# Cross-attention with a mixture of experts on one core: q and k pieces built a batch ahead, shift pieces on GpSimd, and maxima by two instructions for the two query tiles

## The chip, the cores and the metric

The program runs on one core of a Trainium2 chip. The time is device microseconds (us) of one execution. A core has five engines that run their own instruction streams and meet at semaphores: PE (TensorE, matrix products), DVE (VectorE), ACT (ScalarE), POOL (GpSimd) and SP (which issues transfers here). A smaller time is better.

## What is computed

Eight batches of 256 tokens with 128 features. First a cross-attention with 16 heads of 8 features, causal, with a linear position bias per head, then a mixture of 16 experts with two chosen per token.

```
x = x + tanh(g_xattn[0]) * attention(layernorm(x), ctx, ctx)
  scores = q k^T / sqrt(8) + slope[head] * (s - t), masked where s > t
  out    = softmax(scores) v
x = x + tanh(g_ffn[0]) * (routed experts + shared experts)(layernorm(x))
```

## The kernel before

**Tiling.** A batch has two tiles of 128 tokens and four units of four heads each, so the attention has 32 units (b, j), j from 0 to 3. Everything an engine does for a unit stands in a function body(b) of that engine, in a fixed order; there is no scheduler. A unit takes several steps on several engines, and each engine works on different units in one iteration:

- **Operands.** LayerNorm on DVE gives `qhat`. To keep fp32 accuracy with bf16 products, q and k are each cut into three bf16 pieces (high, middle, low), laid out in rows of `qcat` and `kcat`. POOL does this: for half a batch (two units) of q or of k four instructions, a copy of the high piece into three places (L383), a subtraction (L389), a copy of the middle piece into two places (L383), and a subtraction (L393). DVE first copies the context into `kin`, and into `vcat` for v.
- **transposed(b+1 unit ahead), L1043.** PE transposes the pieces of the next unit into `bank_t`; ACT copies them to `qkT` (L908).
- **scores(b, j, a), L1030, L1055, L1059.** For each pair of heads a = 0, 1, PE writes masks and scores into `bank_s`, of which there is one: it holds for two heads 128 columns for query tile 0 and 256 columns for query tile 1.
- **maximum, L552.** One DVE reduction over 128x768 scores gives six values for a pair of heads: for each head one maximum for tile 0, and two for tile 1, one for each block of 128 keys. After both pairs, merge_maxima (L559) joins the two of tile 1 by a minimum of the negated values.
- **shift pieces, L763 and L774.** DVE writes the negated maximum as two bf16 pieces into two rows of `qcat`, so that the next product subtracts it.
- **second, L1069.** PE transposes `qcat` again, now with the shift rows, into `bank_t2`; DVE copies that to `q2T` (second_q, L548).
- **scores_t, L1030, L1081, L1085.** PE computes the shifted scores again, transposed, into `bank_st`, of which there is one; ACT takes the exponential (L914).
- **values, L1096 and L1100**, PE, into `bank_av`; ACT copies that to `avT` (L920); **outputs, L1110**, PE transposes back into `bank_ot`; DVE divides by the sums (L771, L777) and adds to x (L787).

PE in iteration (b, j) does, in this order: scores of unit j, pair 0; second of unit j-1; scores_t of unit j-2, pair 0; transposed of unit j+1; outputs of unit j-4; scores of unit j, pair 1; scores_t of unit j-2, pair 1; values of unit j-3. DVE does: maximum pair 0; q2T copy of j-1; pieces of the next batch's LayerNorm and copies; maximum pair 1, the join, the first shift piece; reciprocal; the second shift piece; the division; the addition to x.

Batch 0, batch 7 and the drain (called b = 8) are written out; batches 1 to 6 are a hardware loop of three rounds over two batches. In batch 7 and the drain the second LayerNorm begins: DVE takes statistics, POOL a power (L436) and a normalisation of two instructions per batch (L443, L446), and PE transposes tokens (tokens_t, L1129) for the router. POOL there also computes the low parts of the expert weights, `w13l` (low_weights, L421). The experts follow from L1250 on, and the change doesn't touch them.

On PE the iteration reads:

```
if exists(b):
    scores(b, j, 0)
if exists(pb):
    second(pb, pj)
if exists(eb):
    scores_t(eb, ej, 0)
...
if exists(b):
    scores(b, j, 1)
```

## Time and profile before

| | |
|---|---|
| median of 3 runs | 275.2 us (275.08 to 275.42) |
| the profiled execution | 275.54 us, of which 273.7 us are the span from the first to the last instruction |
| mean granted TensorE clock | 0.981 |
| busy share of the span | PE 88%, DVE 83%, ACT 57%, POOL 47% |
| first scores to the last batch's start | 14.46 to 125.47 us |
| first expert product (L1250) | 164.48 us |

A busy share is a mean over stages with different limits, so the stages are looked at one by one. PE's matrix products are pipelined, and their recorded durations overlap: the time one takes from PE is the distance from its start to the next start.

### The profile page before, as it was taken

The numbers are of one execution on the slowest core, as the hardware profiler recorded it, in microseconds if no ns is written. First come the engines' busy times: TensorE is split into PE (matmuls) and PEld (weight loads), VectorE is DVE, ScalarE is ACT, GpSimd is POOL, SyncE is SP. The second block draws the span as 40 slices with busy tenths as digits, with TensorE's granted clock in tenths as the row PEclk, the third lists the DMA queues.
The fourth block names the chain that finished last, engine by engine and source line by source line (L and its number), as shares of the span: only waits on it lengthen the run. The fifth ranks groups of instructions, "written<-read, shape, count | busy, mean of one in ns | idle before, by whom it ended". The sixth has DMA issues, their size and how long they took to land.

```text
span 273.7 us, 8792 instructions
## 1 busy us (share of the span) xinstructions
PE 241.3 (88%) x2772; PEld 174.5 (64%) x2776; DVE 226.6 (83%) x751; ACT 157.1 (57%) x303; POOL 129.6 (47%) x228
## 2 busy tenths in 40 slices
PE   8497988888899889989696889999999999999994
PEld 3244555555555555645454537888979897989892
DVE  4668899899999899999978789979797887979642
ACT  1133766676676677758676636465555465646552
POOL 1736436552653545354756712535453444445351
PEclk9889999999999999999869999999999999999999
DMA  7990000000000000000000000000000000000000
GB/s 218 269 225 2 5 2 4 2 1 2 0 0 0 0 0 0 0 0 0 2 0 4 2 0 1 4 1 19 2 22 0 19 0 19 0 19 19 0 22 19
DMA packets 12562, 6.20 MB, mean 23 GB/s; under 512 B 4521, under 2 KB 12284, under 8 KB 12540
## 3 DMA queue, kind: packets, MB, share of 16 engines
q1 hardware_dynamic: 12246, 5.48, 8.2%
q10 hardware_dynamic: 294, 0.44, 0.5%
q8 instruction: 12, 0.20, 0.3%
q14 instruction: 10, 0.08, 0.1%
HBM read 4.87 MB, written 1.05 MB: 22 GB/s over the span
## 4 chain that ended last, share of the span: by engine, by line
DVE 49%; PE 25%; issue 15%; POOL 3%; DVEq 3%; ACT 2%; DMA 1%; POOLq 0%; SPq 0%; ACTq 0%
DVE negmax L552 12%; DVE negmax L559 4%; PE bank_av L1272 4%; DVE q2T L548 3%; DVE u L879 3%; DVE qcat L774 2%; PE bank_t L1043 2%; DVE choice L714 2%; PE bank_av L1155 2%; DVE qcat L763 2%; PE bank_t L1250 2%; DVE choice L726 2%; PE bank_t L1069 2%; PE bank_s L1030 1%; DMA cs<-ctx_in 1%
## 5 line engine op out<-in xcount | busy, mean ns | idle before, releaser
L914 ACT ACTIVATE prob<-bank_st 128x768 f32<-128x768 f32 x64 | 52.4, 818 | 42.1 <-PE bank_st L1085 42.1
L483 POOL TENSOR_TENSOR hid<-u,spreadc 128x256 f32<-128x256 f32 x64 | 47.1, 740 | 60.6 <-DVE u L879 45.3
L552 DVE TENSOR_REDUCE negmax<-bank_s 128x6 f32<-128x768 f32 x64 | 60.7, 948 | 7.1 <-PE bank_s L1059 6.3
L1272 PE MATMUL bank_av<-hid,w 128*128 128x256 f32 x144 | 45.0, 395 | 0.8 <-POOL hid L483 0.2
L995 ACT ACTIVATE s<-bank_t,bcol 128x256 f32<-128x256 f32 x48 | 22.8, 475 | 31.8 <-PE bank_t L1252 31.8
L908 ACT COPY qkT<-bank_t 128x1024 bf16<-128x1024 bf16 x32 | 32.2, 1007 | 9.4 <-PE bank_t L1043 9.2
L879 DVE SCALAR_TENSOR_TENSOR u<-bank_t,bcol,s 128x256 f32<-128x256 f32 x48 | 23.1, 481 | 14.3 <-ACT s L995 14.1
L1250 PE MATMUL bank_t<-xTh,w13h 128*128 (+1 forms) x96 | 34.2, 356 | 0.3 <-ACT spreadc L1009 0.2
L1252 PE MATMUL bank_t<-xTh,w13l 128*128 (+1 forms) x96 | 27.1, 282 | 0.0
L1251 PE MATMUL bank_t<-xTl,w13h 128*128 (+1 forms) x96 | 26.9, 281 | 0.0
L1069 PE MATMUL bank_t<-identb,qcat 128*128 128x128 bf16 x128 | 13.0, 226 | 14.4 <-DVE qcat L774 14.0
L1272 PEld LDWEIGHTS bank_av<-hid,w 128*128 128x128 f32 x144 | 21.8, 188 | 4.1 <-POOL hid L483 3.0
L383 POOL TENSOR_SCALAR qcat<-qhat 128x384 bf16<-128x384 f32 x16 | 8.3, 516 | 28.7 <-DVE qhat L533 14.8
L1030 PE MATMUL bank_s<-maskb 64*128 64x128 bf16 x256 | 18.6, 224 | 3.2 <-DVE negmax L552 1.9
L1069 PEld LDWEIGHTS bank_t<-identb,qcat 128*128 128x128 bf16 x128 | 7.5, 99 | 21.5 <-DVE qcat L774 19.9
L1096 PE MATMUL bank_av<-prob,vcat 128*32 128x256 f32 x256 | 20.9, 399 | 0.0
L1043 PE MATMUL bank_t<-identb,qcat 128*128 128x128 bf16 x128 | 16.9, 227 | 3.9 <-POOL qcat L393 3.9
L1030 PEld LDWEIGHTS bank_s<-maskb 64*128 64x128 bf16 x256 | 7.6, 94 | 19.3 <-DVE negmax L552 12.7
L1250 PEld LDWEIGHTS bank_t<-xTh,w13h 128*128 128x128 f32 x96 | 18.1, 189 | 2.5 <-issue 0.9
L1030 PE MATMUL bank_st<-maskb 64*128 64x128 bf16 x256 | 18.4, 222 | 0.7 <-ACT prob L914 0.6
L1155 PE MATMUL bank_av<-warm 128*128 128x512 bf16 x57 | 17.7, 440 | 1.5 <-DVE warm L491 1.2
L1251 PEld LDWEIGHTS bank_t<-xTl,w13h 128*128 128x128 f32 x96 | 18.1, 189 | 0.9
(154 smaller groups left out, 653.0 us busy)
## 6 DMA issues: line engine op xcount, KB each, us to landing
w<-We_in SPq DMA_DIRECT2D x3, 512.0 KB, 5.5
y_out<-outb SPq DMA_DIRECT2D x8, 128.0 KB, 1.8
xs<-x_in SPq DMA_DIRECT2D x1, 896.0 KB, 7.2
cs<-ctx_in SPq DMA_DIRECT2D x1, 896.0 KB, 9.7
spreadf<-spread_in SPq DMA_DIRECT2D x1, 512.0 KB
maskf<-masks_in ACTq DMA_DIRECT2D x1, 320.0 KB, 4.0
w<-ws_in SPq DMA_DIRECT2D x3, 64.0 KB, 4.1
xs<-x_in SPq DMA_DIRECT2D x1, 128.0 KB, 2.9
```

The costliest lines, as they stand in the source:

```text
L483: g.tensor_tensor(hid[:, slot, :], u[:, slot, :], spreadc[:, slot, :], ALU.mult).then_inc(hid_done, 1)
L552: v.tensor_reduce(negmax[:, j % 2, 2 * a:2 * a + 2, :], bank_s[:, :, 0:3 * P].rearrange("p h (n s) -> p h n s", s=P), AX_X, ALU.max, negat ...
L879: v.scalar_tensor_tensor(target[:, k % SLOTS, :], ps_h[k % SLOTS][:, SEQ:2 * SEQ], bcol[:, CH + k:CH + k + 1], s1[:, k % SLOTS, :], ALU.ad ...
L908: s.copy(qkT[:, j, :, :], ps_t).then_inc(qk_ready, 1)
L914: s.activation(prob[:, j % 2, 2 * a:2 * a + 2, :], bank_st[:, :, 0:3 * P], ACT.Exp).then_inc(exp_done, 1)
L1030: mm(blocks, spread[rows, :], edge[rows, :].unsqueeze(1).to_broadcast([ROWS, 2, ROWS]), start=part == 0, stop=False, skip_group_check=True)
L1069: last = transpose(ps_t2[:, a, t * P:(t + 1) * P], qcat[:, half, t, first + 2 * a:first + 2 * a + 2, :] .rearrange("p h r -> p (h r)"), id ...
L1155: mm(bank_av[:, 0, :], warm[:, 0:P], warm[:, :], start=True, stop=True)
L1250: mm(target, w13h[:, m, k, :], xTh[:, tokens], start=True, stop=False, skip_group_check=True)
L1251: mm(target, w13h[:, m, k, :], xTl[:, tokens], start=False, stop=False, skip_group_check=True)
L1252: last = mm(target, w13l[:, m, k, :], xTh[:, tokens], start=False, stop=True, skip_group_check=True)
L1272: last = mm(ps_y, w2[:, k, :], hid[:, k % SLOTS, :], start=k == 0, stop=k == RCH, skip_group_check=True)
```

## The change

- **Maxima.** One reduction over 768 scores becomes two, one over the 2x128 scores of query tile 0 and one over the 2x256 of tile 1. The joining minimum goes.
- **Shift pieces.** From batch 1 on POOL writes them (a function shift, with a copy and a subtraction on 128x8), one iteration later. In batch 0 DVE still does.
- **second** moves on PE, from behind the scores of pair 0 to behind scores_t of pair 1, ahead of values. The q2T copy on DVE moves behind maximum pair 1.
- **Pieces.** q and k are built a whole batch at a time, in instructions on twice the elements, into buffers that alternate by batch. Half of such a build (two instructions) stands in one iteration. k is built straight from the context, so `kin` goes; v is copied by ACT once a batch (make_v), so DVE's two copies go. For batch 0 DVE builds q, while POOL builds k.
- **Statistics** of the first LayerNorm are taken two batches ahead, in iteration j = 2, and the power in j = 3.
- **Outputs.** `bank_ot` takes two units; DVE divides and scales once for two units, and POOL adds to x (residual).
- **Second LayerNorm.** POOL takes the powers and normalisations of batches 0 to 2 within batch 7. The low expert weights go from POOL to DVE, in six parts in batches 3 to 5; ACT rounds the weights in batch 2 instead of batch 7. DVE clears `cT` in batch 1 instead of before the attention.
- **Loop.** The attention is written out for all batches.
- ACT instead of DVE converts the masks; five idle products of batch 0 that keep PE busy become two.

The diff, cut to its core:

```
+                n = 3 * b
+                if half == 0:
+                    copy(high, v).then_inc(step, 1)
+                    pool.wait_ge(step, n + 1)
+                    g.tensor_tensor(rest[:, :, :], v, rows[:, :, high[0], :], ALU.subtract).then_inc(step, 1)
+                else:
+                    pool.wait_ge(step, n + 2).then_inc(pool_passed, 1)
+                    copy(middle, rest[:, :, :]).then_inc(step, 1)
+                    pool.wait_ge(step, n + 3)
+                    g.tensor_tensor(rows[:, :, low, :], rest[:, :, :], rows[:, :, middle[0], :],
+                                    ALU.subtract).then_inc(built, 1)
...
+            def shift(b, j):
+
+                n, odd = UPB * b + j, b % 2
+                both = negmax[:, j % 2, :, 0:TPB].rearrange("p h n -> p n h")
+                row_hi, row_lo = [qcat[:, odd, :, HPU * j:HPU * (j + 1), R_MAX + part] for part in range(2)]
+                pool.wait_ge(max_done, 2 * n + 2)
+                g.tensor_scalar(row_hi, both, 1.0, 1.0, ALU.mult, ALU.mult).then_inc(chi_done, 1)
+                pool.wait_ge(chi_done, n + 1)
+                g.tensor_tensor(row_lo, both, row_hi, ALU.subtract).then_inc(c_ready, 1)
...
+            def residual(b, pair):
+                m = 2 * b + pair
+                pool.wait_ge(o_read, m + 1)
+                columns = slice(pair * 2 * HPU * DH, (pair + 1) * 2 * HPU * DH)
+                rows = xs[:, tiles(b), columns].rearrange("p n (u c) -> p u n c", u=2)
+                g.tensor_tensor(rows, onorm[:, pair, :, :].rearrange("p (u n) c -> p u n c", u=2), rows,
+                                ALU.add).then_inc(x1_ready, 1)
+
             pool.wait_ge(half_set, 1)
-            build_k(0, 0)
             power(0)
-            build_q(0, 0)
-            build_k(0, 1)
-
-            def low_weights(m):
-                pool.wait_ge(w_hi, m + 1)
-                g.tensor_tensor(w13l[:, m, :, :], w13[:, m, :, :], w13h[:, m, :, :].bitcast(F32),
-                                ALU.subtract).then_inc(w_ready, 1)
+            pool.wait_ge(c0_in, 16)
+            pool.wait_ge(krows_set, 1)
+            build_k(0, 0, 0)
+            build_k(0, 0, 1)
+            first_v()
+            power(1)
+            build_k(1, 1, 0)
+            build_k(1, 1, 1)
...
+            def body(b, odd):
                 for j in range(UPB):
-                    if j == 0 and exists(b):
-                        build_q(b, 1)
-                        if exists(b + 1):
-                            power(b + 1)
-                    if j == 1 and exists(b + 1):
-                        build_k(b + 1, 0)
-                    if j == 2 and exists(b + 1):
-                        build_q(b + 1, 0)
-                    if j == 3 and exists(b + 1):
-                        build_k(b + 1, 1)
-
-            batches(pool, body)
-
-
-            for group in range(len(STAT_GROUPS) - 1):
+                    sb, sj = back(b, j, 1, UPB)
+                    if sb > 0:
+                        shift(sb, sj)
+                    if j == 0 and 0 < b < B - 1:
+                        build_k(b + 1, 1 - odd, 1)
+                    if j in (1, 2) and exists(b + 1):
+                        build_q(b + 1, 1 - odd, j - 1)
+                    if j == 3 and exists(b + 2):
+                        build_k(b + 2, odd, 0)
+                        power(b + 2)
+                    if j % 2 == 1 and exists(b - 1):
+                        residual(b - 1, j // 2)
+                    if b == B - 1 and j > 0:
+                        power2(j - 1)
+                        normalise(j - 1)
+
+            for b in range(B):
+                body(b, b % 2)
+
+            shift(B - 1, UPB - 1)
+            for group in range(3, len(STAT_GROUPS) - 1):
                 power2(group)
                 normalise(group)
-                if group in (0, 2):
-                    low_weights(group // 2)
+                if group in (3, 4):
+                    residual(B - 1, group - 3)
...
             def maximum(b, j, a):
-                dve.wait_ge(s_done, 2 * (UPB * b + j) + a + 1)
-                v.tensor_reduce(negmax[:, j % 2, 2 * a:2 * a + 2, :], bank_s[:, :, 0:3 * P].rearrange(
-                    "p h (n s) -> p h n s", s=P), AX_X, ALU.max, negate=True).then_inc(max_done, 1)
-
-            def merge_maxima(b, j):
-
-                dve.wait_ge(max_done, 2 * (UPB * b + j) + 2)
-                late = negmax[:, j % 2, :, 1:TPB + 1]
-                v.tensor_tensor(late[:, :, 0], late[:, :, 0], late[:, :, 1], ALU.min).then_inc(merge_done, 1)
+                n = UPB * b + j
+                dve.wait_ge(s_done, 2 * n + a + 1)
+                if a == 0:
+                    wait(dve, c_ready, n - 1)
+                pair = negmax[:, j % 2, 2 * a:2 * a + 2, :]
+                v.tensor_reduce(pair[:, :, 0], bank_s[:, :, 0:P], AX_X, ALU.max, negate=True)
+                v.tensor_reduce(pair[:, :, 1], bank_s[:, :, P:3 * P], AX_X, ALU.max, negate=True).then_inc(max_done, 1)
...
+            def low_weights(part):
+
+                m, third = part // 3, part % 3
+                dve.wait_ge(w_hi, m + 1)
+                chunks = slice(third * CH // 3, (third + 1) * CH // 3)
+                last = v.tensor_tensor(w13l[:, m, chunks, :], w13[:, m, chunks, :], w13h[:, m, chunks, :].bitcast(F32),
+                                       ALU.subtract)
+                if third == 2:
+                    last.then_inc(w_ready, 1)
...
+            def body(b, odd):
                 for j in range(UPB):
                     pb, pj = back(b, j, 1, UPB)
                     ob, oj = back(b, j, 4, UPB)
-                    on = UPB * ob + oj
-                    o = bank_ot[:, 0, 0:SEQ].rearrange("p (n h w) -> p n h w", n=TPB, w=QUAD)
+                    m = 2 * ob + oj // 2
+                    o = bank_ot[:, 0, :].rearrange("p (n h w) -> p n h w", n=2 * TPB, w=QUAD)
                     if exists(b):
                         maximum(b, j, 0)
-                    if j == 1 and exists(b + 1):
-                        variance(b + 1)
+                    if j == 0 and exists(b + 1):
+                        make_qhat(b + 1)
+                    if j == 2 and exists(b + 2):
+                        tile_stats(b + 2, 0)
+                        tile_stats(b + 2, 1)
+                        merge_stats(b + 2)
+                        variance(b + 2)
+                    if exists(ob) and oj % 2:
+                        dve.wait_ge(ot_done, UPB * ob + oj + 1)
+                        v.reciprocal(rsum[:, :, :], o[:, :, :, DH]).then_inc(recip_done, 1)
+                        dve.wait_ge(recip_done, m + 1)
+                        wait(dve, x1_ready, m - 1)
+                        if m == 0:
+                            dve.wait_ge(tg_ready, 1)
+                        v.scalar_tensor_tensor(onorm[:, oj // 2, :, :].rearrange("p n (h d) -> p (n h) d", d=DH),
+                                               o[:, :, :, 0:DH].rearrange("p n h d -> p (n h) d"), tg[:, 0:1],
+                                               rsum[:, :, :].rearrange("p n h -> p (n h)").unsqueeze(2).to_broadcast(
+                                                   [P, 2 * TPB * HPU, DH]), ALU.mult, ALU.mult).then_inc(o_read, 1)
+                    if b == B - 1:
+                        tile_stats_2(j)
+                    if exists(b):
+                        maximum(b, j, 1)
                     if exists(pb):
                         second_q(pb, pj)
...
-                    if exists(b):
-                        maximum(b, j, 1)
-                        row_hi, row_lo = shift_rows(j)
-                        merge_maxima(b, j)
-                        dve.wait_ge(merge_done, UPB * b + j + 1)
+                    if b == 0:
+                        row_hi, row_lo = shift_rows(j, odd)
+                        dve.wait_ge(max_done, 2 * j + 2)
                         v.tensor_copy(row_hi, maxima(j)).then_inc(chi_done, 1)
-
-                    if isinstance(b, int) and b == B:
+                        dve.wait_ge(chi_done, j + 1)
+                        v.tensor_tensor(row_lo, maxima(j), row_hi, ALU.subtract).then_inc(c_ready, 1)
+                    if b == 1:
+                        padding(j)
+                    if 3 <= b < 6 and j % 2:
+                        low_weights(2 * (b - 3) + j // 2)
...
                     if exists(b):
                         scores(b, j, 0)
-                    if exists(pb):
-                        second(pb, pj)
                     if exists(eb):
...
-                        keep_warm(5)
+                        keep_warm(2)
                     if exists(eb):
                         scores_t(eb, ej, 1)
+                    if exists(pb):
+                        second(pb, pj, odd if j > 0 else 1 - odd)
                     if exists(ab):
-                        values(ab, aj)
+                        if ab == 0 and aj == 0:
+                            pe.wait_ge(ones_v_set, 1)
+                        values(ab, aj, odd if j == UPB - 1 else 1 - odd)
```

PE, one iteration inside a batch (here of batch 7, which is written out in both): before, second (L1069) stands behind the scores of pair 0.

```order
L1030 MATMUL bank_s<-maskb 128x2x64 x4
L1055 MATMUL bank_s<-qkT 128x128 x2
L1059 MATMUL bank_s<-qkT 128x256 x2
L1069 MATMUL bank_t<-identb,qcat 128x128 x4
L1030 MATMUL bank_st<-maskb 128x2x64 x4
L1081 MATMUL bank_st<-q2T,qkT 128x256 x2
L1085 MATMUL bank_st<-q2T,qkT 128x128 x2
```

In the changed kernel the same iteration (L1084, L1109, L1113 are the scores, L1135 and L1139 scores_t, L1097 transposed, L1165 outputs, L1123 second, L1150 and L1154 values):

```order
L1084 MATMUL bank_s<-maskb 128x2x64 x4
L1109 MATMUL bank_s<-qkT 128x128 x2
L1113 MATMUL bank_s<-qkT 128x256 x2
L1084 MATMUL bank_st<-maskb 128x2x64 x4
L1135 MATMUL bank_st<-q2T,qkT 128x256 x2
L1139 MATMUL bank_st<-q2T,qkT 128x128 x2
L1123 MATMUL bank_t<-identb,qcat 128x128 x4
L1150 MATMUL bank_av<-prob,vcat 32x256 x4
L1154 MATMUL bank_av<-prob,vcat 32x128 x4
```

The four transposes of second moved down by the work of two scores_t, transposed, outputs and a scores.

DVE, the second part of an iteration j = 1 in a middle batch before, from the maximum of pair 1 on (L559 is the join, L763 and L774 the shift pieces, L787 the addition to x; rows for registers stand between):

```order
L552 TENSOR_REDUCE negmax<-bank_s 128x6
L559 TENSOR_TENSOR negmax<-negmax 128x4
L762 REGISTER_ALU
L763 CAST qcat<-negmax 128x2x4
L771 RECIPROCAL rsum<-bank_ot 128x8
L774 TENSOR_TENSOR qcat<-negmax,qcat 128x2x4
L777 TENSOR_TENSOR onorm<-bank_ot,rsum 128x64
L787 ISA
L787 SCALAR_TENSOR_TENSOR xs<-onorm,tg,xs 128x2x32
```

The whole iteration j = 1 in the changed kernel (L593 and L594 are the two reductions, L805 and L810 the division of two units, L585 the q2T copy):

```order
L593 TENSOR_REDUCE negmax<-bank_s 128x2
L594 TENSOR_REDUCE negmax<-bank_s 128x2
L805 RECIPROCAL rsum<-bank_ot 128x16
L810 SCALAR_TENSOR_TENSOR onorm<-bank_ot,tg,rsum 128x128
L593 TENSOR_REDUCE negmax<-bank_s 128x2
L594 TENSOR_REDUCE negmax<-bank_s 128x2
L585 COPY q2T<-bank_t 128x512
```

The join, both shift pieces and the addition have gone from behind the maximum, each maximum is two instructions, the division has moved ahead of the second one, and the q2T copy stands last.

POOL at the end of the attention, in the changed kernel (L424 and L426 are the last shift, L443 residual, L469 the power, L476 and L479 the normalisation):

```order
L443 TENSOR_TENSOR xs<-onorm,xs 128x2x2x32 [waits o_read,xh_ready]
L469 TENSOR_TENSOR rstd<-var,minus_half 128x4 [waits var2_ready]
L476 TENSOR_TENSOR centred<-xs,mv 128x256 [waits rstd2_ready]
L479 TENSOR_TENSOR xh<-centred,rstd 128x256 [waits centred_done]
L476 TENSOR_TENSOR centred<-xs,mv 128x256 [waits xh_ready]
L479 TENSOR_TENSOR xh<-centred,rstd 128x256 [waits centred_done]
L443 TENSOR_TENSOR xs<-onorm,xs 128x2x2x32 [waits o_read,xh_ready]
L469 TENSOR_TENSOR rstd<-var,minus_half 128x2 [waits var2_ready]
L476 TENSOR_TENSOR centred<-xs,mv 128x256 [waits rstd2_ready]
L479 TENSOR_TENSOR xh<-centred,rstd 128x256 [waits centred_done]
```

Before, no addition to x stood in this queue:

```order
L436 TENSOR_TENSOR rstd<-var,minus_half 128x4 [waits var2_ready,xh_ready]
L443 TENSOR_TENSOR centred<-xs,mv 128x256 [waits rstd2_ready]
L446 TENSOR_TENSOR xh<-centred,rstd 128x256 [waits centred_done]
L443 TENSOR_TENSOR centred<-xs,mv 128x256 [waits xh_ready]
L446 TENSOR_TENSOR xh<-centred,rstd 128x256 [waits centred_done]
L436 TENSOR_TENSOR rstd<-var,minus_half 128x2 [waits var2_ready,xh_ready]
L443 TENSOR_TENSOR centred<-xs,mv 128x256 [waits rstd2_ready]
L446 TENSOR_TENSOR xh<-centred,rstd 128x256 [waits centred_done]
```

The normalisation of batches 4 and 5 now stands behind the first half of batch 7's addition to x, and that of batch 6 behind the second half.

## Rows read from the trace of the kernel before

**Rows 1.** Stages: length, busy time of each engine (instructions), clock.
```profile
14.40:30.05 15.65, 13.55 (x174) 7.52 (x176) 12.76 (x31) 6.68 (x8) 7.26 (x16) 0.97 0.45 89
30.05:125.45 95.40, 84.17 (x1492) 52.74 (x1489) 88.70 (x273) 65.59 (x98) 47.09 (x102) 1.00 0.00 1
125.45:144.50 19.05, 16.11 (x240) 9.91 (x240) 16.86 (x56) 13.36 (x20) 11.33 (x15) 0.82 0.01 2
144.50:164.40 19.90, 15.76 (x156) 8.54 (x153) 16.57 (x75) 10.03 (x23) 10.01 (x14) 1.00 0.01 1
```

**Rows 2.** Waits, batches 1 to 6: total, times, longest.
```profile
PEld bank_t L1069 <- DVE qcat L774: 13.2, 21, 0.8
PEld bank_s L1030 <- DVE negmax L552: 12.7, 47, 0.5
```

**Rows 3.** DVE groups, batches 1 to 6: busy us, mean ns, idle before.
```profile
L552 DVE TENSOR_REDUCE negmax<-bank_s 128x6 f32<-128x768 f32 x48 | 45.5, 947 | 1.9 <-PE bank_s L1059 1.3 <-issue 0.6
...
L774 DVE TENSOR_TENSOR qcat<-negmax,qcat 128x8 bf16<-128x8 f32 x24 | 6.7, 281 | 0.0
L787 DVE SCALAR_TENSOR_TENSOR xs<-onorm,tg,xs 128x64 f32 x23 | 6.7, 289 | 3.1 <-DVE onorm L777 2.0
L559 DVE TENSOR_TENSOR negmax<-negmax 128x4 f32<-128x4 f32 x24 | 6.3, 261 | 0.8
...
L763 DVE CAST qcat<-negmax 128x8 bf16<-128x8 f32 x24 | 4.5, 186 | 0.8
```

**Rows 4.** Timeline of PE, one iteration of batch 7: start, length.
```profile
129.71 0.40 PE L1069 MATMUL bank_t<-identb,qcat 128*128 128x128 bf16 x4
130.04 0.29 PE L1030 MATMUL bank_st<-maskb 64*128 64x128 bf16 x4
...
131.20 0.29 PE L1030 MATMUL bank_s<-maskb 64*128 64x128 bf16 x4
...
131.49 0.28 PE L1030 MATMUL bank_st<-maskb 64*128 64x128 bf16 x4
...
132.80 0.29 PE L1030 MATMUL bank_s<-maskb 64*128 64x128 bf16 x4
...
135.58 0.61 PE L1069 MATMUL bank_t<-identb,qcat 128*128 128x128 bf16 x4 [2.32 <-DVE qcat L774]
```

**Rows 5.** Timeline of DVE, batch 7, the same stretch.
```profile
131.70 0.96 DVE L552 TENSOR_REDUCE negmax<-bank_s 128x6 f32<-128x768 f32 x1
132.69 2.38 DVE L559 TENSOR_TENSOR negmax<-negmax 128x4 f32<-128x4 f32 x1
```

**Rows 6.** Timeline of POOL, batch 7.
```profile
131.04 0.62 POOL L443 TENSOR_TENSOR centred<-xs,mv 128x256 f32<-128x256 f32 x1
...
132.43 2.62 POOL L421 TENSOR_TENSOR w13l<-w,w13h 128x1152 fp32r<-128x1152 f32 x1
```

**Rows 7.** POOL groups, batches 1 to 6.
```profile
L383 POOL TENSOR_SCALAR kcat<-kin 128x384 bf16<-128x384 f32 x12 | 6.1, 512 | 0.0
...
L389 POOL TENSOR_TENSOR krest<-kin,kcat 128x128 f32<-128x128 f32 x12 | 5.2, 430 | 1.0
...
L411 POOL TENSOR_TENSOR rstd<-var,minus_half 128x2 f32<-128x2 f32 x6 | 4.2, 708 | 15.3 <-DVE var L527 15.3
```

**Rows 8.** Timeline of all engines, the start.
```profile
4.54 0.17 DVE L527 TENSOR_SCALAR var<-mv 128x2 f32<-128x2 f32 x1
...
8.06 0.72 POOL L411 TENSOR_TENSOR rstd<-var,minus_half 128x2 f32<-128x2 f32 x1
...
11.91 0.27 PE L1043 MATMUL bank_t<-identb,qcat 128*128 128x128 bf16 x2 [3.93 <-POOL qcat L393]
...
15.30 0.96 DVE L552 TENSOR_REDUCE negmax<-bank_s 128x6 f32<-128x768 f32 x1 [1.94 <-PE bank_s L1059]
```

**Rows 9.** Timeline of PE, the drain.
```profile
146.52 0.40 PE L1069 MATMUL bank_t<-identb,qcat 128*128 128x128 bf16 x4 [1.70 <-DVE qcat L774]
...
164.48 0.38 PE L1250 MATMUL bank_t<-xTh,w13h 128*128 128x256 f32 x1
```

268 lines of the change are left out of this document (126 added, 142 removed).

## The prediction

> **What bounds the kernel now.** First the stage table [rows 1]: batches 1 to 6 take 95.40 us for 24 units, 3.98 us each, at full clock; batch 7 takes 19.05 us, the drain 19.90. In batches 1 to 6 DVE is busy for 88.70 of 95.40 us, PE for 84.17, ACT and POOL far less. Then the waits of that stage [rows 2]: the transposes of second (L1069) wait 13.2 us for the shift piece that DVE writes, and the scores 12.7 us for the maximum, since there is one bank of scores. So PE and DVE take turns: DVE's maximum, join and shift pieces lie between two pieces of PE's work. Then how much PE needs when nothing holds it. In the iteration of [rows 4] it starts second at 129.71 and the next iteration's scores at 132.80 without a gap that ends on anybody: 3.09 us, and the scores themselves take 0.29 (131.20 to 131.49). So 3.38 us per unit is PE's floor, against 3.98 now; 0.60 is to be had.
>
> **The change, part by part.**
>
> *DVE's queue.* In 24 units the shift pieces (6.7 + 4.5 us), the join (6.3) and the addition to x (6.7) go [rows 3], 24.2 us together; the two copies that also go I leave uncounted. That leaves 88.70 - 24.2 = 64.5 us, 2.7 per unit. Added are two reductions per unit. The trace has no short reduction. An instruction on 8 elements (the shift piece's cast, 0.186 us [rows 3]) is nearly all fixed cost; part of it is hidden behind the neighbour, so the price is between 0 and 0.19. I take 0.10, in the middle, since nothing shown is nearer to one end. With 0.2 added, DVE is busy for 2.9 us of a unit and is no longer the bound.
>
> The Trainium skill (Perfetto Trace Analysis, Optimizing Scalar/DVE Operations) gives about 125 ns per instruction of DVE on PSUM. No row here has it by itself; by that figure the sum below would be about 0.7 us longer (an estimate: 0.025 us on 28 units).
>
> *The loop that stays.* Scores of pair 0, their maximum, scores of pair 1 use one bank. From the scores' start to the maximum's start it is 0.50 us (131.20 to 131.70), the maximum takes 0.95, and the next scores start 0.14 later (132.66 to 132.80), of which I take 0.10 [rows 3 to 5]. With the second reduction this is 0.50 + 0.95 + 0.10 + 0.10 = 1.65 us. PE's own work between the two scores, now without second, is 0.29 plus the 1.16 from 130.04 to 131.20, so 1.45: PE waits 0.20 there. The other half, with second and values, is 3.38 - 1.45 = 1.93 and covers its maximum. The unit takes 1.65 + 1.93 = 3.58; at the ends, 3.48 (second reduction free) and 3.67 (0.19). The wait that goes from second comes back by a third as one for the maximum. I take 3.55.
>
> *Shift pieces on POOL.* They are issued as soon as POOL sees the maximum, and second asks for them half an iteration and more later: scores, scores_t, transposed, outputs, scores and scores_t stand in between, some 2 us. POOL's price for 8 elements is not in the trace: at most that of 128 (0.43, [rows 7]), so with two of them and semaphores at most 1.1 us. Hidden at both ends, if POOL's queue is free.
>
> *POOL's queue.* A whole-batch piece costs between once and twice the half-batch one: copies 0.51 to 1.02, subtractions 0.43 to 0.86 [rows 7], and the subtraction on 256 elements that the trace has takes 0.62 [rows 6]. Eight of them per batch are 3.8 to 7.5 us. With four shifts (at most 4.4), one power (0.71) and two additions on 128 elements (0.86), a batch costs POOL at most 13.5 us, 3.4 per unit: under 3.55 even at the upper end. I price it at nothing; the cover is the 2 us ahead of second.
>
> *Contention.* DVE's join took 2.38 us in batch 7 when POOL subtracted weights for 2.62 [rows 5, 6], and means 0.261 elsewhere, while all reductions out of PSUM average 0.947 [rows 3]. The operations of DVE that go are those that POOL can hold up. The Trainium skill (SBUF — State Buffer, Who interferes with whom) says that a DVE instruction with two SBUF inputs, or in a two-port mode, contends with POOL, and others don't; the trace agrees, with the 2.38 us. Left are the six parts of the weights, in odd iterations of batches 3 to 5. A third of POOL's 2.62 us, 0.87, bounds one from above; half of it is hidden behind the scores, so for these six and ACT's rounding of weights in batch 2 I add 1.0 us (0 to 4).
>
> *Batches 1 to 6:* 24 x 3.55 + 1.0 = 86.2, so -9.2 us (-11.9 at 3.48 with nothing added; -3.3 at 3.67 with 4).
>
> *Batch 7.* 19.05 us now hold that 2.38 us wait, after which PE's clock falls: the stage's granted clock is 0.82 on average [rows 1], and the same four transposes take 0.61 at 135.58 against 0.40 [rows 4]. Weights are done before: 4 x 3.55, plus an allowance of 0.6 for ACT's copies of weights and for statistics, is 14.8, so -4.2 (-3 to -5).
>
> *Start and batch 0.* The first transposes start at 11.91, waiting for POOL, whose power for the LayerNorm starts only at 8.06, behind pieces of k, though its input is there at 4.71 [rows 8]. The power now comes first, and q and k are built at the same time: 3.3 us earlier. Clearing buffers and the statistics of batch 1 now stand ahead of the first maximum on DVE, so I count 2.6 for the maximum's start at 15.30 (1 to 4), and 1.0 of batch 0's 15.65 us [rows 1] for copies that go (0 to 2). Together -3.6.
>
> *Drain.* Shift (7,3) no longer waits 1.70 us [rows 9]. But POOL's normalisation of batches 4 and 5 now queues behind the first half of batch 7's addition to x, which waits for its outputs: about 1.0 later (0 to 1.6). That of batch 6 queues behind the second half, and the last power behind it: 0.71 + 2 x 0.62 = 1.95 us [rows 6, 7] that were done in advance before. Sum +1.25 (-0.5 to +3). The experts after 164.48 [rows 9] are not touched.
>
> *Sum:* -9.2 - 4.2 - 3.6 + 1.25 = -15.75 against the profiled execution's 275.54: 259.8. The median of the runs is 0.3 lower, so 259.5.
>
> **The rivals.**
>
> *POOL sets the pace.* Shift pieces stand in order behind builds, a power and an addition: in iteration j = 3 POOL has at the upper prices 1.1 + 1.02 + 0.86 + 0.71 + 0.43 = 4.1 us. If prices are still higher (twice the elements and wider strides), second waits again. At 3.8 us a unit: 24 x 3.8 + 1 = 92.2 (-3.2), batch 7 -3.2, start -3.6, drain +1.25: 266.5. For it: one late queue, four users. Against: POOL is busy for 47.09 of 95.40 us [rows 1]. The Trainium skill (Perfetto Trace Analysis, Optimizing Scalar/DVE Operations) warns that moving work between DVE and GpSimd might not help, as they share a port into SBUF; this case would be it. The trace bears that out for the join alone.
>
> *PE at its floor everywhere.* If the second reduction hides and the drain loses nothing: 3.45 a unit gives -12.6, batch 7 -4.7, start -4.5, drain 0: 253.5.
>
> *Slower: the clock.* After the 2.32 us wait at 135.58 the clock had fallen, and PE's work took 0.61 against 0.40 [rows 4]. The place is transposed of a batch's first unit, which waits for a whole batch of pieces instead of half. If POOL comes 2.3 us after PE there, each of seven batches loses the wait and about 1.5 units at 3.4 x 0.61/0.40 = 5.2 instead of 3.55, so 2.3 + 2.5 = 4.8 us. Seven times that is 33 us against 15.75 gained: 293. It decides from about 2.3 us of such loss per batch.
>
> *No change.* The chain could be one that no row shows, as the fetch of written-out code. Batch 7 is written out already and PE runs there without gaps [rows 4], so I give it little. It would give 275.
>
> **How the numbers follow.** Forecast (254 to 264) 0.67; POOL's pace (264 to 270) 0.14; floor (250 to 254) 0.11; slower 0.05; no change 0.03. A measurement of this kernel tells about 0.2%, 0.55 us, from no change. Faster is 0.67 + 0.14 + 0.11 = 0.92, same 0.03, slower 0.05. The predicted time is 259.5. The range from 251.5 to 267.5 leaves out the two last cases, part of POOL's and a little of the floor.
>
> **What would show it.** In the profile after: units of batches 1 to 6 at 3.5 to 3.6 us; no wait of second for shift pieces; a wait of the scores of pair 1 for the second reduction, 0.1 to 0.3 us each; DVE's busy share there near 80% and PE's above 90%; batch 7 near 15 us at full clock; first maximum near 12.7 us; the drain longer by 1 us, with POOL's normalisation behind the addition to x. Wrong would be: second waiting for POOL; a unit at 3.8 us or more; a clock below 1.00 in batches 1 to 6; a reduction pair above 1.15 us.

## The result, and the profile after

| | before | after |
|---|---|---|
| median of the runs, us | 275.31 | 263.03 (262.01 to 265.72) |
| ratio, 95% interval | | 0.957 (0.951 to 0.963) |
| profiled execution, us | 275.54 | 265.72 |

The kernel is faster by 12.3 us. The forecast was 259.5 us, with a range of 251.5 to 267.5, so the time lies within it, 3.5 us above its middle. The profiled execution is the slowest of those taken; a second set of runs of the same kernel (`after_again` below) gave 263.50 us and a profile of 263.43.

The stage table of the changed kernel, with the same cuts as [rows 1] and the start and the experts added: stage, length, busy time of PE, PEld, DVE, ACT and POOL (instructions), granted clock, DMA share, GB/s.

```profile
0.00:11.60 11.60, 8.69 (x35) 3.57 (x36) 8.88 (x28) 3.25 (x5) 5.29 (x12) 1.00 0.93 245
11.60:29.54 17.94, 14.28 (x169) 8.06 (x171) 13.97 (x40) 7.37 (x9) 8.94 (x13) 0.82 0.53 113
29.54:114.17 84.63, 79.94 (x1492) 55.11 (x1489) 75.15 (x192) 71.85 (x104) 50.76 (x108) 1.00 0.01 3
114.17:128.73 14.56, 13.02 (x244) 8.75 (x240) 13.23 (x45) 11.67 (x18) 7.61 (x18) 1.00 0.01 2
128.73:154.12 25.39, 20.60 (x158) 10.61 (x154) 13.02 (x60) 9.97 (x22) 10.36 (x18) 0.73 0.01 2
154.12:263.80 109.68, 102.56 (x688) 91.97 (x686) 84.42 (x292) 58.84 (x154) 46.94 (x64) 0.99 0.04 10
```

Against [rows 1]: the start is 2.80 us shorter (14.40 before), batch 0 2.29 longer, batches 1 to 6 10.77 shorter, batch 7 4.49 shorter, the drain 5.49 longer. Two stages have a low granted clock: batch 0 at 0.82 and the drain at 0.73, where before they had 0.97 and 1.00.

**Batches 1 to 6.** One unit on PE, from the scores of pair 0 (L1084) to the next ones, with the last step of values (L1154):

```profile
33.18 0.29 PE L1084 MATMUL bank_s<-maskb 64*128 64x128 bf16 x4
...
34.84 0.29 PE L1084 MATMUL bank_s<-maskb 64*128 64x128 bf16 x4 [0.15 <-DVE negmax L594]
...
36.30 0.40 PE L1154 MATMUL bank_av<-prob,vcat 128*32 128x128 f32 x8
36.63 0.29 PE L1084 MATMUL bank_s<-maskb 64*128 64x128 bf16 x4
```

This unit takes 3.45 us, in halves of 1.66 and 1.79 (forecast 1.65 and 1.93). In the profile of `after_again` 16 of the 24 units take that long, six 3.53 to 3.59 and two 3.92. The wait list of the first profile, for this stage (total, times, longest), has this one row in which PE waits for DVE:

```profile
PE bank_s L1084 <- DVE negmax L594: 3.1, 19, 0.2
```

It is the wait that the second reduction was forecast to bring, 0.16 us each; no row has second (L1123) waiting for shift pieces. Next are the DVE groups of the two reductions (busy us, mean ns) and the POOL groups of the shift pieces. Their prices were bounded at 0 to 0.19 us for the second reduction and at 0.43 for a piece:

```profile
L594 DVE TENSOR_REDUCE negmax<-bank_s 128x2 f32<-128x512 f32 x48 | 32.7, 681 | 0.0
L593 DVE TENSOR_REDUCE negmax<-bank_s 128x2 f32<-128x256 f32 x48 | 20.2, 420 | 8.0 <-PE bank_s L1113 7.6
```

```profile
L426 POOL TENSOR_TENSOR qcat<-negmax,qcat 128x8 bf16<-128x8 f32 x23 | 6.9, 302 | 1.9
L424 POOL TENSOR_SCALAR qcat<-negmax 128x8 bf16<-128x8 f32 x24 | 5.6, 232 | 29.5 <-DVE negmax L594 29.0
```

The two reductions overlap. On DVE's timeline of this unit:

```profile
33.70 0.40 DVE L593 TENSOR_REDUCE negmax<-bank_s 128x2 f32<-128x256 f32 x1
34.02 0.68 DVE L594 TENSOR_REDUCE negmax<-bank_s 128x2 f32<-128x512 f32 x1
```

The second starts 0.32 us after the first, so the pair ends 1.00 us after its start, against 0.947 for the one reduction [rows 3]: 0.05 us more. The Trainium skill (Perfetto Trace Analysis, Optimizing Scalar/DVE Operations) gives about 125 ns of engine time per instruction of DVE on PSUM; the trace shows less than half of it for the added one here, 0.05 us, and the measurement decides.

**The drain.** First PE's waits for POOL, then POOL's queue:

```profile
137.69 0.44 PE L1184 MATMUL bank_t<-cst,xh 128*128 128x128 f32 x2 [1.38 <-POOL xh L479]
139.13 0.66 PE L1184 MATMUL bank_t<-cst,xh 128*128 128x128 f32 x2 [1.00 <-POOL xh L479]
...
146.22 0.69 PE L1184 MATMUL bank_t<-cst,xh 128*128 128x128 f32 x2 [2.10 <-POOL xh L479]
```

```profile
134.83 0.46 POOL L443 TENSOR_TENSOR xs<-onorm,xs 128x128 f32<-128x128 f32 x1 [2.80 <-DVE onorm L810]
135.25 1.01 POOL L469 TENSOR_TENSOR rstd<-var,minus_half 128x4 f32<-128x4 f32 x1
...
143.66 0.46 POOL L443 TENSOR_TENSOR xs<-onorm,xs 128x128 f32<-128x128 f32 x1 [4.58 <-DVE onorm L810]
144.07 0.71 POOL L469 TENSOR_TENSOR rstd<-var,minus_half 128x2 f32<-128x2 f32 x1
```

The power for batches 4 and 5 has its input at 133.74 (DVE's variance starts at 133.57 and takes 0.17) and starts at 135.25, behind the first addition to x of batch 7 (residual, L443). The transposes of the normalised tokens (tokens_t, L1184) then wait three times, 4.48 us together. In stretches of 4 us, with the granted clock as the third number from the end:

```profile
132.00:136.00 4.00, 3.88 (x48) 2.25 (x48) 3.52 (x18) 3.40 (x6) 1.20 (x3) 1.00 0.00 0
136.00:140.00 4.00, 1.62 (x8) 0.88 (x6) 1.48 (x7) 0.87 (x3) 2.77 (x5) 0.90 0.02 4
140.00:144.00 4.00, 4.00 (x27) 1.81 (x25) 1.96 (x9) 0.78 (x2) 0.34 (x1) 0.50 0.00 0
```

PE is busy for 1.62 of 4 us while it waits, and after that the clock is at 0.50, the lower of its two levels (1.2 of 2.4 GHz).

### The profile page after: what moved, and what is told of

Same layout as the page of the kernel before. It is cut to its first block, busy times and chain, and to the rows that moved or that the text cites. A ratio compares the mean times of both kernels' runs of the same rounds, so it can differ in the third digit from the quotient of the medians.

```text
span 263.8 us, 8270 instructions
## 1 busy us (share of the span) xinstructions
PE 239.1 (91%) x2770; PEld 178.1 (67%) x2770; DVE 208.7 (79%) x653; ACT 162.9 (62%) x311; POOL 129.9 (49%) x231
## 4 chain that ended last, share of the span: by engine, by line
PE 39%; DVE 37%; issue 14%; ACT 3%; POOL 3%; DVEq 2%; DMA 1%; POOLq 0%; ACTq 0%
DVE negmax L594 7%; PE bank_av L1150 5%; PE bank_av L1331 4%; PE bank_s L1084 4%; DVE negmax L593 3%; DVE u L922 3%; PE bank_t L1123 3%; PE bank_t L1097 2%; DVE choice L748 2%; PE bank_av L1154 2%; PE bank_s L1113 2%; PE bank_st L1084 2%; PE bank_av L1210 2%; PE bank_t L1309 2%; DVE choice L760 2%
## 5 line engine op out<-in xcount | busy, mean ns | idle before, releaser
L959 ACT ACTIVATE prob<-bank_st 128x768 f32<-128x768 f32 x64 | 51.9, 812 | 13.5 <-PE bank_st L1139 13.4
L594 DVE TENSOR_REDUCE negmax<-bank_s 128x2 f32<-128x512 f32 x64 | 43.5, 680 | 0.0
L593 DVE TENSOR_REDUCE negmax<-bank_s 128x2 f32<-128x256 f32 x64 | 26.9, 420 | 11.7 <-PE bank_s L1113 11.1
L1084 PE MATMUL bank_s<-maskb 64*128 64x128 bf16 x256 | 18.7, 222 | 9.3 <-DVE negmax L594 7.6
L1084 PEld LDWEIGHTS bank_s<-maskb 64*128 64x128 bf16 x256 | 8.5, 94 | 24.1 <-issue 21.7
L424 POOL TENSOR_SCALAR qcat<-negmax 128x8 bf16<-128x8 f32 x28 | 6.5, 231 | 32.6 <-DVE negmax L594 31.9
L1150 PE MATMUL bank_av<-prob,vcat 128*32 128x256 f32 x256 | 21.3, 407 | 0.0
L1210 PE MATMUL bank_av<-warm 128*128 128x512 bf16 x55 | 19.5, 491 | 1.2 <-DVE warm L529 1.2
L1084 PE MATMUL bank_st<-maskb 64*128 64x128 bf16 x256 | 18.4, 217 | 1.2 <-ACT prob L959 1.2
L1113 PE MATMUL bank_s<-qkT 51*128 51x256 bf16 x128 | 18.4, 273 | 0.0
L1135 PE MATMUL bank_st<-q2T,qkT 53*128 53x256 bf16 x128 | 18.3, 272 | 0.0
```

What stands on the lines that cost most here:

```text
L593: v.tensor_reduce(pair[:, :, 0], bank_s[:, :, 0:P], AX_X, ALU.max, negate=True)
L594: v.tensor_reduce(pair[:, :, 1], bank_s[:, :, P:3 * P], AX_X, ALU.max, negate=True).then_inc(max_done, 1)
L959: s.activation(prob[:, j % 2, 2 * a:2 * a + 2, :], bank_st[:, :, 0:3 * P], ACT.Exp).then_inc(exp_done, 1)
L1084: mm(blocks, spread[rows, :], edge[rows, :].unsqueeze(1).to_broadcast([ROWS, 2, ROWS]), start=part == 0, stop=False, skip_group_check=True)
L1150: mm(bank_av[h * QUAD:(h + 1) * QUAD, 0, 0:SEQ], vcat[:, odd, 0, HPU * j + h, :], prob[:, j % 2, h, 0:SEQ], start=True, stop=False, skip_g ...
```

## The experiments

Theory: the new place of second and the move of the pieces to POOL together shorten the unit; in the drain the order of POOL's queue brings waits, and the clock comes down after them, which the forecast left out. Rivals are named with each run. All times are medians; runs from `after_again` to `e3_constants_pool` share a chip, as do the four from `e4_join` to `e7_drain_idle_products`, and the four from `e8_late_warm5` to `e11_first_late`.

**The yardstick**, the changed kernel as it is.

> The changed kernel once more, unaltered, as the yardstick for the runs on the same chip. Its runs so far lie between 262.0 and 265.7 us and follow the granted clock (0.986 down to 0.958). If that spread is its own, it shows again here, 261.5 to 266 us with a median near 263.0; if it came with the chip of the first runs, the runs here lie within 0.5 us of each other.

Measured: 263.50 us (263.09 to 264.03), ratio to before 0.956 (0.951 to 0.960). The runs lie within 0.94 us, so most of the first set's spread of 3.7 us did not come again. Batch 0 and the drain of its profile:

```profile
11.84:27.54 15.70, 11.53 (x171) 6.92 (x171) 13.71 (x39) 7.23 (x9) 9.10 (x13) 1.00 0.62 137
...
126.52:151.88 25.36, 20.58 (x157) 10.58 (x153) 12.97 (x60) 9.97 (x22) 10.37 (x18) 0.73 0.01 2
```

The drain is the same in both executions, 25.36 and 25.39 us. Batch 0 is not: 15.70 us at full clock here, 17.94 at 0.82 in the first. So the drain's loss is in both profiles, and batch 0's is not. (The runs below that leave these additions in place and do not fill the drain's waits have 25.37 to 25.39 us there in `e2_warm5`, `e3_constants_pool` and `e6_shift_dve`, 24.01 in `e4_join` and 28.05 in `e5_second_early`.)

**Late additions.** Both additions of batch 7 stand one group later in POOL's queue.

```
-                if group in (3, 4):
-                    residual(B - 1, group - 3)
+                if group in (4, 5):
+                    residual(B - 1, group - 4)
+            pool.wait_ge(x1_ready, 2 * B)
```

> POOL's two additions to x of batch 7 stand one group later in its queue: the first behind the normalisation of batches 4 and 5, the second behind that of batch 6. Theory (the drain is long because normalisations queue behind these additions, which wait for the last outputs; PE then waits 1.38, 1.00 and 2.10 us for them and its clock falls to 0.50 after that): those three waits go, the drain falls from 25.4 to 20.5 to 22 us at a clock of 0.9 or more, and the kernel takes 258 to 259.5 us. Rival (the drain is long for another reason, the products that keep PE's clock up having less to cover, or DVE's own order): the waits move to another releaser, the drain stays above 24 us and the time within 0.7 us of the changed kernel's.

Measured: 256.00 us, 7.5 less than the yardstick; ratio to before 0.930 (0.925 to 0.934). The drain:

```profile
129.10:147.63 18.53, 15.96 (x158) 8.60 (x154) 12.90 (x60) 9.88 (x22) 10.42 (x18) 1.00 0.01 2
```

It is 6.83 us shorter and at full clock; of the three waits one is left, of 0.94 us, where the kernel before has one of 0.95. The theory holds, and the gain is above what was expected. PE's busy time for the same work (157 and 158 instructions in the records) fell from 20.58 to 15.96, which is 4.6 of the 6.8 us.

**The first addition alone.** The second stays ahead of the normalisation of batch 6.

```
-                if group in (3, 4):
-                    residual(B - 1, group - 3)
+                if group == 4:
+                    residual(B - 1, 0)
+                    residual(B - 1, 1)
```

> Of the two additions to x of batch 7 only the first is moved, behind the normalisation of batches 4 and 5; the second stays ahead of the normalisation of batch 6. With both moved the drain took 18.5 us, with none 25.4. Theory (each delays what stands behind it, and the longest wait, 2.10 us for batch 6, belongs to the second): the waits for batches 4 and 5 fall from 1.38 and 1.00 us to 0 and about 0.9, as with both moved, that for batch 6 stays at 1.5 to 2.5 us, the clock falls only there, drain 20.5 to 23 us, kernel 258.5 to 261 us. Rival (the first alone makes the loss, the second only waits in the shadow of it): drain 18.5 to 19.5 us, kernel 256 to 257 us.

Measured: 259.51 us (259.06 to 260.55). The drain and the wait that is left longest:

```profile
126.26:147.94 21.68, 17.03 (x157) 9.24 (x154) 12.91 (x60) 9.98 (x22) 10.41 (x18) 0.92 0.01 2
```

```profile
140.94 0.44 PE L1185 MATMUL bank_t<-cst,xh 128*128 128x128 f32 x2 [2.62 <-POOL xh L479]
```

Moving the first gives 25.36 - 21.68 = 3.7 us, moving the second as well 21.68 - 18.53 = 3.2. Each addition costs by itself; the wait of 2.62 is a little above the expected 1.5 to 2.5.

**Idle products in the waits.** POOL's order is that of the changed kernel; PE computes products that nobody reads (fill, into `bank_st`) where it would wait.

```
...
                             logits(j)
+                            fill(5 if j == 1 else 8)
                             tokens_t(2 * j + 2)
                         if j < 2:
+                            fill(3)
                             tokens_t(2 * j + 3)
```

> GpSimd's order as in the changed kernel; in the drain PE gets 5, 3 and 8 idle products (each on 128x512) ahead of the transposes of batches 4, 5 and 6, where it waited 1.38, 1.00 and 2.10 us. Of the 6.9 us that the later additions to x brought in the drain, 2.2 were idle time of PE and 4.6 the longer time of the same work at the lower clock. Theory (the clock falls because of those waits, and most of the loss is the clock): with the idle products in the waits the clock of the drain rises from 0.73 to 0.95 or more and the drain falls from 25.4 to 20.5 to 22 us, kernel 258.5 to 260.5 us. Rival (the clock falls for another reason, or the idle products only take the place of the wait): drain at 24.5 us or more, kernel within 1 us of the changed one's or slower.

Measured: 259.84 us (259.05 to 262.21). The drain, and the place of the longest wait:

```profile
127.82:149.41 21.59, 19.04 (x171) 10.02 (x169) 12.87 (x60) 9.97 (x22) 10.36 (x18) 1.00 0.01 2
```

```profile
141.12 1.90 PE L1215 MATMUL bank_st<-warm 128*128 128x512 bf16 x8
143.97 0.44 PE L1184 MATMUL bank_t<-cst,xh 128*128 128x128 f32 x2 [0.95 <-POOL xh L479]
```

The transposes still come no earlier than POOL lets them (idle products and what is left of the wait, 2.85 us together), but the clock stays at 1.00 and the drain is 25.36 - 21.59 = 3.8 us shorter. This tells the two apart: 3.8 us of the drain are the clock, and 21.59 - 18.53 = 3.1 are the waits themselves. (PE's busy time alone gave 4.6 and 2.2. With the clock up PE comes to the transposes earlier and waits longer there, 2.85 us for 2.10 at the third, so the clock is worth less than the 4.6.)

**Second in its old place**, the pieces on POOL.

```
                     if exists(b):
                         scores(b, j, 0)
+                    if exists(pb):
+                        second(pb, pj, odd if j > 0 else 1 - odd)
...
-                    if exists(pb):
-                        second(pb, pj, odd if j > 0 else 1 - odd)
                     if exists(ab):
```

> second goes back behind the scores of pair 0, the rest as in the changed kernel. Theory (the place of second on PE is what hides the shift pieces, now on GpSimd): PE waits for GpSimd's shift subtraction about 0.4 us or more in every unit, the unit grows to 3.9 us or more, batches 1 to 6 from 84.5 to 94 to 98 us, kernel 273 to 277 us. Rival (taking the pieces off DVE is the gain and the place of second is of no weight): unit at 3.45 to 3.55 us, kernel within 1.5 us of the changed one's.

Measured: 278.12 us, ratio to before 1.006 (1.003 to 1.009): the whole gain is gone. The profiled execution took 280.39 us, so only batches 1 to 6, at full clock, are read from it. Their window, and the wait for the pieces:

```profile
30.95:123.15 92.20, 83.53 (x1492) 53.32 (x1489) 74.78 (x192) 68.31 (x104) 50.97 (x108) 1.00 0.01 3
```

```profile
PEld bank_t L1123 <- POOL qcat L426: 8.9, 23, 0.6
```

After a first unit of 3.57 the units take 3.71 to 3.96 us, and second waits 0.39 us each time: the place of second is needed. The stage is below the expected 94 to 98; the total is above the expected 277, so other stages pay as well.

**Pieces on DVE**, second in its new place.

```
-                    if sb > 0:
-                        shift(sb, sj)
...
-                    if b == 0:
+                    if exists(b):
                         row_hi, row_lo = shift_rows(j, odd)
-                        dve.wait_ge(max_done, 2 * j + 2)
+                        dve.wait_ge(max_done, 2 * (UPB * b + j) + 2)
...
```

> Shift pieces on DVE in every batch, behind the q2T copy, with second in its new place; the rest as in the changed kernel. Theory (both are needed: 0.19 + 0.28 us a unit more bring DVE's work from 3.13 to 3.6 us, above the unit of 3.45): the unit grows to 3.6 to 3.7 us, batches 1 to 6 from 84.5 to 87 to 90 us with DVE busy above 95%, kernel 267 to 270 us. Rival (the new place of second alone is the gain, and DVE's free time takes the pieces): unit at 3.45 to 3.5 us, kernel within 1 us of the changed one's or faster.

Measured: 270.61 us, ratio to before 0.980 (0.975 to 0.985). Batches 1 to 6, the group of the cast (the first shift piece), and one cast on DVE's timeline with what POOL does meanwhile:

```profile
27.27:118.93 91.66, 79.83 (x1492) 54.96 (x1490) 87.17 (x242) 72.66 (x105) 39.48 (x61) 1.00 0.01 3
```

```profile
L820 DVE CAST qcat<-negmax 128x8 bf16<-128x8 f32 x25 | 11.3, 451 | 0.0
```

```profile
88.66 0.68 DVE L820 CAST qcat<-negmax 128x8 bf16<-128x8 f32 x1
```

```profile
88.63 0.67 POOL L395 TENSOR_TENSOR kcat<-krest,kcat 128x256 bf16<-128x256 f32 x1
```

The stage is 7.2 us longer than the yardstick's 84.42, above the expected 90. The cast takes 0.451 us instead of 0.186 [rows 3]: the one shown ends at 89.34 and POOL's subtraction at 89.30. The Trainium skill (SBUF — State Buffer, Who interferes with whom) says of the pair of ports that GpSimd shares with a DVE instruction in a two-port mode that "Whoever issues first gets the shared pair for the whole instruction"; the trace agrees, with a cast that lasts until POOL's instruction ends. A cast at 85.34, with no instruction of POOL beside it, takes 0.17 us, and its unit 3.45, as in the changed kernel; the units that start at 80.97, 88.68 and 96.40, with casts of 0.61, 0.68 and 0.61 us beside POOL's builds, take 4.20 to 4.26. So what makes this stage long is that DVE is held, rather than the work as such that was expected.

So of these two edits neither gives much alone: 95.40 us before, 92.20 with the pieces on POOL, 91.66 with second moved, 84.42 with both. The other parts of the change are in the last three, and no run has them without both edits, so how much of the 3.2 and 3.7 us is theirs is not shown.

**One reduction and the join.**

```
...
-                v.tensor_reduce(pair[:, :, 0], bank_s[:, :, 0:P], AX_X, ALU.max, negate=True)
-                v.tensor_reduce(pair[:, :, 1], bank_s[:, :, P:3 * P], AX_X, ALU.max, negate=True).then_inc(max_done, 1)
+                v.tensor_reduce(negmax[:, j % 2, 2 * a:2 * a + 2, :], bank_s[:, :, 0:3 * P].rearrange(
+                    "p h (n s) -> p h n s", s=P), AX_X, ALU.max, negate=True).then_inc(max_done, 1)
+                if a == 1:
+                    dve.wait_ge(max_done, 2 * n + 2)
+                    late = negmax[:, j % 2, :, 1:TPB + 1]
+                    v.tensor_tensor(late[:, :, 0], late[:, :, 0], late[:, :, 1], ALU.min).then_inc(merge_done, 1)
...
```

> One reduction over 768 scores again, with the joining minimum behind the second one of a unit, in DVE's queue; shift pieces stay on GpSimd and wait for the join; everything else as in the changed kernel. Theory (the loop scores, maximum, scores holds the first half of a unit, and the second reduction costs it 0.07 us: the pair ends 1.02 us after its start, one reduction took 0.947): first half 1.65 to 1.58 us, unit 3.45 to 3.38, batches 1 to 6 from 84.5 to 82.5 to 83.2 us, kernel 261.5 to 262.5 us. Rival (the join costs DVE 0.26 us a unit and is held up when GpSimd builds pieces, so the split into two is what pays): the unit stays at 3.45 us or grows by 0.1 to 0.3, batches 1 to 6 at 85 us or more, kernel 264 to 270 us.

Measured: 262.43 us (262.08 to 263.79). Batches 1 to 6, the drain, and PE's last wait for POOL in it:

```profile
27.41:112.02 84.61, 81.21 (x1493) 54.08 (x1490) 75.98 (x171) 71.36 (x105) 50.62 (x108) 1.00 0.01 3
...
126.55:150.56 24.01, 18.09 (x156) 9.60 (x153) 12.92 (x60) 9.97 (x22) 10.36 (x18) 0.86 0.01 1
```

```profile
142.70 0.69 PE L1188 MATMUL bank_t<-cst,xh 128*128 128x128 f32 x2 [2.68 <-POOL xh L480]
```

Neither expectation fits whole: twelve units take 3.38 to 3.42 us, as the theory says, ten 3.48 to 3.68 and two 3.92, and the stage is as long as with two reductions. The median is 1.1 us lower than the yardstick's, on another chip. In the profiles that difference lies in the drain, 24.01 us at 0.86 against 25.36 at 0.73: the first two waits are the same in both, 1.38 and 1.00 us, but here the clock fell only after the third. The join was therefore run again on top of the late additions (`e10_late_join`, below).

**Batch 0**, on the changed kernel: five idle products for two (`e2_warm5`), and the constants of the second buffers and the clearing of `vcat` moved from DVE to POOL (`e3_constants_pool`).

```
-                        keep_warm(2)
+                        keep_warm(5)
```

> Batch 0 gets its five idle products on PE back, in place of two, in two iterations. Theory (batch 0 takes 17.95 us instead of 15.65 because PE's clock falls to 0.82 on average there, and fewer idle products let it fall): clock of batch 0 at 0.93 or more, the stage 1 to 2 us shorter, kernel 261 to 262 us. Rival (batch 0 is held by DVE, which writes shift pieces next to POOL's builds, and the clock falls because PE waits): the clock rises a little, the stage stays within 0.5 us, and so does the kernel.

```
+                    if b == 0 and j == 2:
+                        later_constants()
...
-            v.memset(vcat[:, :, :, :, DH:QUAD].rearrange("p f n h w -> p (f n h) w"), 0.0).then_inc(values_clear, 1)
...
-            for n in range(TPB):
-                v.tensor_copy(qcat[:, 1, n, :, R_SLOPE:R_MAX], slopes)
...
```

> The clearing of the buffer of v, its ones, and the constant columns of the second buffers of q and k go from DVE's queue ahead of the first maximum to POOL's queue in iteration j = 2 of batch 0. Theory (the first maximum, now at 13.20 us, waits for these on DVE while PE's first scores stand ready at 12.1): the first maximum comes at 12.2 to 12.5 us, PE's clock does not fall at 16 us, start and batch 0 together 1 to 2.5 us shorter, kernel 260.5 to 262 us. Rival (DVE's work is only pushed along: batch 0 is set by the maxima, shift pieces and copies of DVE that follow, or POOL's later pieces for batch 1 now come too late): first maximum earlier, but batch 0 longer by as much, kernel within 0.5 us of the changed one or slower.

Measured: 262.90 us (262.25 to 264.38) and 262.57 us (261.43 to 263.96), ratios to before 0.953 (0.949 to 0.958) and 0.951 (0.947 to 0.956). With the constants moved the first maximum comes at 12.26 us, instead of 13.20 and 13.44 in the two profiles of the changed kernel. Batch 0 takes 15.96 us at a clock of 0.92 with five products, and 16.25 at 0.89 with the constants moved, so neither keeps the clock up. The intervals overlap the yardstick's, and batch 0 in the changed kernel's two profiles differs by more than these edits give: inconclusive. So both were run on top of the late additions, with the join as a third.

> The late additions to x of batch 7 together with five idle products instead of two in batch 0. With the late additions alone the times fell into two groups, 255.9 to 256.0 us and 258.2 to 258.8 us; the profiled one was of the upper group and had batch 0 at 18.25 us and a clock of 0.82 there. Theory (the upper group is batch 0 with its clock down, and more idle products hold the clock): the times stay in one group at 255.5 to 256.5 us, batch 0 at 15.7 to 16.2 us. Rival (the fall of the clock in batch 0 has another cause and comes by chance): two groups as before, or all between 256 and 259 us.

> The late additions to x of batch 7 together with the constants and the clearing for the second buffers moved from DVE's queue ahead of the first maximum to GpSimd. Alone that brought the first unit from 4.6 to 3.3 us but made the third slower (4.9 us). Theory (the wait for the first maxima is what lets PE's clock fall in batch 0): one group of times at 255 to 256 us, batch 0 at 15.0 to 15.8 us. Rival (the work is only pushed along and waits come at the third unit): 256 to 259 us, batch 0 at 16 us or more.

> As the run with late additions and five idle products, and with one reduction over 768 scores and the joining minimum on DVE. In the join run batches 1 to 6 took 84.61 us against 84.42 to 84.63 in three of the changed kernel: units of 3.38 us where GpSimd builds nothing, 3.62 where it does, against 3.45 to 3.59. Theory (split and join are of equal price here): within 0.5 us of the run with late additions and five idle products. Rival (the join is dearer or cheaper by the 0.07 us a unit that the lower units show): 1.5 to 2.5 us apart from it.

All three have the late additions; the first adds the five idle products, the second the moved constants, the third the five idle products and the join. Measured: 256.42 us (256.19 to 257.62), 256.27 (255.72 to 257.06) and 256.40 (256.14 to 256.69). Batch 0 of each, in that order:

```profile
11.73:28.02 16.29, 12.82 (x174) 7.43 (x177) 13.92 (x39) 7.23 (x9) 9.07 (x13) 1.00 0.60 135
```

```profile
11.78:26.77 14.99, 11.49 (x168) 6.95 (x171) 12.89 (x33) 7.22 (x9) 11.23 (x19) 1.00 0.64 137
```

```profile
11.74:27.63 15.89, 12.98 (x175) 7.39 (x177) 13.79 (x34) 7.28 (x9) 9.08 (x13) 1.00 0.50 133
```

The join makes no difference: 256.40 against 256.42, batches 1 to 6 at 84.64 and 84.46. That settles it: two reductions without a join cost what one with a join does, and the split of the maxima that the title names is not where the gain comes from. With the constants moved batch 0 takes 14.99 us, but batches 1 to 6 take 84.81, and the median is no lower than with the late additions alone (256.27 against 256.00). The theories of the first two runs, one narrow group of times, fit only in part: the times spread over 1.3 to 1.4 us each, and batch 0 with five products is 16.29 where 15.7 to 16.2 was expected. With the late additions alone two of six executions had taken 258.2 us or more (the profiled one with batch 0 at 18.25 us and 0.82); none of the 18 here did. That fits a clock that falls in batch 0 in some executions, but six executions each are few, the profiles with two idle products show 1.00 as well as 0.82, and one with five shows 0.92, so the cause of that fall stays open.

The late additions, with or without one of these edits, beat both kernels: 256.0 to 256.4 us.

## Why the prediction was right, and where it was off

**The unit: right.** The first half of the loop was forecast at 1.65 and is 1.66; second no longer waits, and the wait for the second reduction took its place at 0.16 us (0.1 to 0.3 forecast). The second reduction costs 0.05 us, within 0 to 0.19 and below the 0.10 taken. (That no short reduction was to be had is wrong: the trace of before has two of 32 elements and one of 192 out of PSUM, L619, at 0.188 and 0.348 us. With 0.947 for 768, a line gives about 0.15 us of fixed time, an estimate within the same bounds.) The second half is 1.79 instead of 1.93, because PE's floor of 3.38 us was misread. The iteration of [rows 4] was said to have no gap that ends on anybody, but the last step of values takes 0.47 us there, up to the scores at 132.80, and 0.33 now (36.30 to 36.63):

```profile
132.33 0.40 PE L1100 MATMUL bank_av<-prob,vcat 128*32 128x128 f32 x8
```

The 0.14 between them was a wait for the maximum, which ended at 132.66. PE's own work is 3.24 us, and the rest of the 3.45 is the wait. Hence -10.8 to -11.0 us in batches 1 to 6 instead of -9.2.

The 1.0 us added for contention and for ACT's rounding measures 84.42 - 24 x 3.45 = 1.6, little of it contention. The units with the six parts of the weights take 3.45 us like the others. Two units of 3.92 make 0.94 of it: there scores_t waits 0.29 us for ACT's exponential, which is late because it stands behind a rounding of 1.16 us. Most of the rest are the units j = 2 of 3.58, where DVE takes the statistics two batches ahead between its two maxima; no term had these.

DVE's busy share is 89%, not 80%. Its new parts of the weights and the clearing of `cT` were not in that figure (5.4 us). And the 24.2 us taken off were recorded durations, which overlap: before, those of all DVE groups of the stage add up to 103.7 us, and DVE is busy for 88.70 [rows 1].

**Batch 7: right**, -4.5 against -4.2, at full clock; this is read from the traces, as no run moves the weights alone. **Start: near.** The 2.6 us were for the first maximum, which comes at 13.2 to 13.4 instead of 12.7 us, so 1.9 to 2.1 earlier than before, within the 1 to 4; the first scores come 2.6 to 2.8 earlier. **Batch 0: wrong by 1 to 3.3 us.** The 1.0 us for copies that go did not show: 15.70 us at full clock against 15.65 before, the lower end of its 0 to 2, and 17.94 where the clock falls.

**Drain: the term that was mis-sized**, +1.25 us forecast (-0.5 to +3), +5.5 measured, outside its own range. The step named the right instructions: the normalisation queues behind the additions. The stall that goes was priced at -1.7, the two delays at 1.0 + 1.95 = 2.95; measured, the drain without the delays is 18.53 - 19.90 = -1.4, and the waits are 3.1. What failed is that the sum stopped there: PE at half clock adds 3.8 us, which the sum put at nothing. The prediction had that mechanism among its rivals, with the price from [rows 4], but looked for it only at the transposes of each batch's first unit, where PE does not wait.

**The rivals.** POOL does not set the pace; its pieces are hidden as the forecast said, and the run with second in its old place shows what they cost unhidden. The warning that DVE and GpSimd share a port did not decide: moving the pieces to POOL is worth 7.2 us of the stage once second has moved. The floor's 3.45 us is what most units take, but not for its reason: the second reduction does not hide, and PE's own work is less than was read. The drain loses, against its other condition. The clock did fall, but in the drain, and in batch 0 of some executions. The rival of no change is out, by the 12.3 us.

Summed against the yardstick's profile: start -2.6, batch 0 0.0, batches 1 to 6 -11.0, batch 7 -4.5, drain +5.5, experts +0.3, together -12.2 in the span. The forecast's -15.75 had the drain 4.2 us too low and batch 0 1.0 too low, and batches 1 to 6 1.8 too high. That the total lies so near is partly luck: what batches 1 to 6 gained beyond the forecast made up for more than a third of what the drain lost beyond it.

## What to carry to other kernels

Where a queue runs in order, an instruction that waits for late data delays everything behind it: put it behind the work whose input is already there (here three lines, 7.5 us). A wait on PE can be paid for twice: with its length, and with the lower clock of the work after it; the trace of before gives both numbers for the 2.32 us wait in batch 7. It does not always come so: after the wait of 1.70 us that ends at 146.52 the same four transposes took 0.40 us again [rows 9]. When two edits aim at one wait, look for what each needs of the other, since each part alone may give a third of the whole.
